# A two-layer decoder on one core: the router's picks, the picked rows' attention and the expert loop rebuilt

## The diff under test

- Picks: `Sel` is built by one VectorE instruction as eight 128x32 pieces; batch b's picks go to the 32 output partitions of b, as column tiles, two accumulation steps instead of eight. `SelT` is two transposes instead of eight, and the rows are put back by matmuls on 32 partitions each.
- The gathered rows are transposed unscaled; the rms factor is applied where the products leave PSUM (with the bias on VectorE, or on ScalarE for v, whose bias is added behind the attention).
- The rotation is two instructions over 512 elements and two over 256, all on VectorE. Pieces of projections, rotations, scores, softmax and output projection follow the new lists `FFN_PE`, `FFN_DVE`, `FFN_ACT`.
- The scaling of layer 0's second part is two instructions for a tile instead of four.
- The experts go in pairs: one copy for the transposed rows of two blocks, three transposes for the hidden columns instead of four, and the 48 last hidden rows of the two blocks stand at partitions 0 and 64 and are multiplied from there. These 48 rows of the weights no longer lie in SBUF for all experts, but are loaded per block (`ld2`).
- The last six blocks use accumulators 0 and 1 only. Accumulator 2 is read first, and all are read in four pieces.
- Layer 1's orders are new, with one more warming matmul.

```diff
+NPAIR = (NB + 1) // 2
+
+ACC = [j % NY for j in range(NB - 6)] + [0, 1, 0, 1, 0, 1]
+NTH = [ACC[:j].count(ACC[j]) for j in range(NB)]
...
+FFN_PE = """qkv.4@0 qkv.5@2 qkv.0@7 qkv.1@3 qkT.16@4 qkT.20@5 qkv.2@6 qkT.0@1 qkv.3@0 fS.0@2 qkT.4@7 qkv.6@3 fS.1@4 qkT.8@5
+    qkv.7@6 fS.2@1 qkT.12@0 fT.0@7 fS.3@2 fT.1@4 fO.0@5 fT.2@1 fW.0@3 fO.1@0 fT.3@7 fO.2@2 fW.1@3 fO.3@4 fW.2@3 fW.3@3"""
+FFN_DVE = """qkv.4 rot.16 qkv.5 rot.20 qkv.0 rot.0 qkv.1 rot.4 qkv.2 rot.8 fS.0 qkv.3 rot.12 fS.1 fN.0 fS.2 fN.1 fS.3 fN.2
+    fO.0 fN.3 fO.2 fW"""
+FFN_ACT = """qkT.16 qkT.20 qkT.0 qkT.4 fS.0 qkv.6 qkT.8 fS.1 qkT.12 fS.2 fT.0 fS.3 fT.1 qkv.7 fT.2 fO.1 fT.3 fO.3"""
+ROTS = (16, 20, 0, 4, 8, 12)
...
-        for j in range(3):
-            add("et", j, banks=[j % 2])
-        add("eu", 0, banks=[2])
-        for j in range(NB + 1):
-            if j + AHEAD < NB:
-                add("ldx", j + AHEAD)
-            if j + 1 < NB:
-                add("eu", j + 1, banks=[2 + (j + 1) % 2])
-            if j < NB:
-                add("eh", j, banks=[4 + j % 2])
-            if j:
-                add("ed", j - 1, banks=[6 + (j - 1) % 2])
-            if j + 3 < NB:
-                add("et", j + 3, banks=[(j + 3) % 2])
+        add("ld2", 0)
+        add("ld2", 1)
+        for q in range(2):
+            add("et", q, banks=[q])
+        for j in range(2):
+            add("eu", j, banks=[2 + j])
+        for q in range(NPAIR + 1):
+            for j in (2 * q + AHEAD, 2 * q + AHEAD + 1):
+                if j < NB:
+                    add("ldx", j)
+            if q + 2 < NPAIR:
+                add("ld2", q + 2)
+            if q:
+                add("ed", q - 1, banks=[5, 6][:len(blocks_of(q - 1))])
+            if q < NPAIR:
+                add("eh", q, banks=[4])
+            if q + 2 < NPAIR:
+                add("et", q + 2, banks=[q % 2])
+            for j in (2 * q + 2, 2 * q + 3):
+                if j < NB:
+                    add("eu", j, banks=[2 + j % 2])
...
+            def ld2(q):
+                if q >= 3:
+                    for u in fills("ed", q - 3):
+                        e.wait_ge(u.full, u.f + 1)
+                for j in blocks_of(q):
+                    r = number(256 + j, (NE - 1) * 48)
+                    rows = slice(64 * (j % 2), 64 * (j % 2) + 48)
+                    e.dma_start(w2[q % 3][rows, :], D["wd2"][bass.ds(r, 48), :]).then_inc(sem(f"w2_{q % 3}"), 16)
 
             def out():
-                for i in range(NY):
-                    e.wait_ge(sem(f"y{i}"), 16 * (NB // NY))
-                    e.dma_start(yb[i], D[f"y{i}"][0:1024, :].rearrange("(t p) n -> p t n", p=128)).then_inc(sem(f"yb{i}"), 16)
+                for i in (2, 0, 1):
+                    e.wait_ge(sem(f"y{i}"), 16 * ACC.count(i))
+                    for q in range(4):
+                        src = D[f"y{i}"][256 * q:256 * q + 256, :].rearrange("(t p) n -> p t n", p=128)
+                        e.dma_start(yb[i][:, 2 * q:2 * q + 2, :], src).then_inc(sem(f"yb{i}_{q}"), 16)
...
-                for t in range(8):
-                    e.wait_ge(sem("sel"), t + 1)
-                    a = mm(u3.t[:, 0:256], Sel[:, t, :], xh[:, t, :], t == 0, t == 7)
-                a.then_inc(u3.full, 1)
+                e.wait_ge(sem("sel"), 1)
+
+                def picks(u, n, src):
+                    for c in range(2):
+                        for b in range(4):
+                            a = mm(u.t[32 * b:32 * b + 32, 0:n], Sel[:, 4 * c + b, :], src(b, c), c == 0, c == 1)
+                    a.then_inc(u.full, 1)
+
+                picks(u3, 256, lambda b, c: xh[:, 2 * b + c, :])
                 e.wait_ge(sem("d_f"), 16)
-                for t in range(8):
-                    a = mm(u4.t[:, 0:128], Sel[:, t, :], rope[:, t % 2, :], t == 0, t == 7)
-                a.then_inc(u4.full, 1)
-                for t in range(8):
-                    a = mm(u5.t[:, 0:4], Sel[:, t, :], scz[:, t, 0:4], t == 0, t == 7)
-                a.then_inc(u5.full, 1)
-                for u, hf in ((u6, 0), (u7, 1)):
-                    for t in range(4 * hf, 4 * hf + 4):
-                        a = tr(u.t[:, (t % 4) * 128:(t % 4) * 128 + 128], Sel[:, t, :])
-                    a.then_inc(u.full, 1)
-
-            def rms(k):
-                u = fill(f"rms{k}")
-                room(u)
-                warm(u.t[:, :], (5, 8)[k - 1])
-                e.wait_ge(sem("xn"), k)
+                picks(u4, 128, lambda b, c: rope[:, c, :])
+                picks(u5, 4, lambda b, c: scz[:, 2 * b + c, 0:4])
...
+            def rms1():
+                u, u3 = fill("rms1"), fills("gather")[0]
+                room(u)
+                e.wait_ge(u3.free, u3.k + 1)
+                for c in range(2):
+                    a = tr(u.t[:, c * 128:c * 128 + 128], xs[:, c * 128:c * 128 + 128])
+                a.then_inc(u.full, 1)
+
+            def selT():
+                u = fill("selT")
+                room(u)
+                warm(u.t[:, :], 2)
+                for c in range(2):
+                    a = tr(u.t[:, c * 128:c * 128 + 128], Sel[:, 4 * c:4 * c + 4, :].rearrange("p k s -> p (k s)"))
+                a.then_inc(u.full, 1)
...
-            def fW():
-                u = fill("fW")
-                room(u)
-                e.wait_ge(sem("d_fo"), 16)
-                for h in range(16):
-                    if h % 4 == 0:
-                        o = fill("fO", h // 4)
-                        e.wait_ge(o.free, o.k + 1)
+            def fW(g):
+                u, o = fill("fW", 0), fill("fO", g)
+                if g == 0:
+                    room(u)
+                    e.wait_ge(sem("d_fo"), 16)
+                e.wait_ge(o.free, o.k + 1)
+                for h in range(4 * g, 4 * g + 4):
                     a = mm(u.t[:, 0:256], oT[:, h, :], fwo[:, h, :], h == 0, h == 15)
-                a.then_inc(u.full, 1)
+                if g == 3:
+                    a.then_inc(u.full, 1)
...
+            def put():
+                us = fills("put")
+                for u in us:
+                    room(u)
                 for c in range(2):
-                    a = mm(u.t[:, c * 256:c * 256 + 256], SelT[:, 2 * b + c, :], xs1, True, True)
-                a.then_inc(u.full, 1)
+                    for b, u in enumerate(us):
+                        rows = slice(32 * b, 32 * b + 32)
+                        a = mm(u.t[:, c * 256:c * 256 + 256], SelT[rows, c, :], xs1[rows, :], True, True)
+                        if c:
+                            a.then_inc(u.full, 1)
...
+            def eh(q):
+                u, h = fill("eh", q), HM[q % 2]
+                for j in blocks_of(q):
+                    w = fill("eu", j)
+                    e.wait_ge(w.free, w.k + 1)
+                if q < 2:
+                    e.wait_ge(sem("hm0"), 2)
+                room(u)
+                for i, at in enumerate((0, 128, 240)[:len(blocks_of(q)) + 1]):
+                    a = tr(u.t[:, i * 128:i * 128 + 128], h[:, at:at + 128])
+                a.then_inc(u.full, 1)
+
+            def ed(q):
+                us, w = fills("ed", q), fill("eh", q)
                 e.wait_ge(w.free, w.k + 1)
-                room(u)
-                for k in range(2):
-                    a = mm(u.t[:, 0:352], xbT[j % 3][:, k, :], w_(j, 352 * k, 352), k == 0, k == 1)
-                a.then_inc(u.full, 1)
-
-            def eh(j):
-                u, w = fill("eh", j), fill("eu", j)
-                e.wait_ge(w.free, w.k + 1)
-                room(u)
-                tr(u.t[:, 0:128], hm[j % 2][:, 0:128])
-                tr(u.t[:, 128:256], hm[j % 2][:, 128:256]).then_inc(u.full, 1)
-
-            def ed(j):
-                u, w = fill("ed", j), fill("eh", j)
-                e.wait_ge(w.free, w.k + 1)
-                room(u)
-                mm(u.t[:, 0:256], hT_[j % 2][:, 0:128], w_(j, 704, 256), True, False)
-                mm(u.t[:, 0:256], hT_[j % 2][:, 128:256], w_(j, 960, 256), False, True).then_inc(u.full, 1)
+                for u, j in zip(us, blocks_of(q)):
+                    room(u)
+                    mm(u.t[:, 0:256], hT_[q % 2][:, 2 * (j % 2), :], w_(j, 704, 256), True, False)
+                e.wait_ge(sem(f"w2_{q % 3}"), 32 * (q // 3) + 16 * len(us))
+                for u, j in zip(us, blocks_of(q)):
+                    rows = slice(64 * (j % 2), 64 * (j % 2) + 48)
+                    mm(u.t[:, 0:256], hT_[q % 2][rows, 1, :], w2[q % 3][rows, :], False, True).then_inc(u.full, 1)
...
-                    own.mark(e.tensor_scalar(rx[:, t, 1:2], rx[:, t, 1:2], 1.0 / 16.0, None, ALU.mult))
-                    again()
-                    a = e.tensor_scalar(z[ic], u.t[:, ic * 256:ic * 256 + 256], mvx[:, t, 0:1], rx[:, t, 1:2],
-                                        ALU.subtract, ALU.mult)
-                    if ic == 0:
-                        own.mark(a)
-                    else:
-                        a.then_inc(u.free, 1)
```

(185 more changed lines are left out.)

300 lines of the change are left out of this document (123 added, 177 removed), and 66 rows, old and new, of the table ORDERS.

## The computation

```python
# layer 0, part 2: cross attention whose weights are the output (no values)
kv  = k_v @ W_k.T + b_k                      # k_v is (4, 256, 64)
sim = (p @ kv) @ kv.T * 256 ** -0.5
sim = (sim - mean) * rsqrt(var + 1e-6) * ln_gamma + ln_beta
out = softmax(sim)

# layer 0, part 3: of each batch, 32 rows are picked by a score
scores = h @ w_router ; idx = sort(top_k(scores, 32))
x = h[b, idx]                                # 128 rows of 256
n = x * rsqrt(mean(x * x) + 1e-6) * ln1_w
q, k, v = n @ wq + bq, n @ wk + bk, n @ wv + bv   # 16 q heads, 8 k and v heads of 128
q, k = q * cos + rotate_half(q) * sin, k * cos + rotate_half(k) * sin
x1 = x + (softmax(causal(q @ k.T / sqrt(128))) @ v) @ wo
x2 = x1 + mlp(rms_norm(x1) * ln2_w)          # silu(. @ w_gate) * (. @ w_up) @ w_down, 1024 wide
out = h with the picked rows set to sigmoid(score) * x2 + (1 - sigmoid(score)) * x

# layer 1, part 3: 28 experts, each row goes to its 6 best
cw = weights of the 6 best of softmax(x @ gate.T), normalised, else 0
for e in range(28):
    y += cw[:, e] * ((silu(x @ wg[e]) * (x @ wu[e])) @ wd[e])      # 256 -> 176 -> 256
```

## The kernel as it stood

| | |
|---|---|
| median of 3 runs | 846.7 us (843.29 to 969.93) |
| profiled execution | 843.79 us, its span 842.0 us |
| TensorE busy, mean granted clock | 730.4 us (87%), 0.929 |
| VectorE busy | 487.9 us (58%) |
| ScalarE busy | 330.9 us (39%) |
| GpSimd busy | 316.8 us (38%) |

### Profiler output for the unedited kernel

The page is one execution under the profiler, slowest core; times in us unless marked ns, Lnnn a source line. Parts: engine busy times, 40 slices in busy tenths (PEclk is TensorE's granted clock), DMA queues, the critical chain, the costliest instruction groups (busy, mean ns, idle before and its releaser), DMA issues.

```text
span 842.0 us, 14852 instructions
## 1 busy us (share of the span) xinstructions
PE 730.4 (87%) x4830; PEld 541.0 (64%) x4837; DVE 487.9 (58%) x1397; ACT 330.9 (39%) x1016; POOL 316.8 (38%) x302
## 2 busy tenths in 40 slices
PE   8898998989878889989898899998529999999990
PEld 6766676767525577767775687665316777777760
DVE  2567648788764836444555566665504555555563
ACT  2465545656310321344344746776102222222220
POOL 3143434454310402022131130514553666666661
PEclk9999999999999999968779999999559999999995
DMA  8999996002041005741211003922675666666747
GB/s 320 298 349 350 349 350 235 1 2 78 31 177 67 0 1 123 169 88 44 61 26 26 2 1 92 407 91 74 259 272 112 114 106 115 106 113 107 113 56 217
DMA packets 83928, 115.79 MB, mean 138 GB/s; under 512 B 6604, under 2 KB 75405, under 8 KB 82830
## 3 DMA queue, kind: packets, MB, share of 16 engines
q1 hardware_dynamic: 70028, 97.94, 36.8%
q0 software_dynamic: 13104, 16.52, 12.6%
q10 hardware_dynamic: 722, 0.37, 0.2%
HBM read 58.18 MB, written 56.63 MB: 136 GB/s over the span
## 4 chain that ended last, share of the span: by engine, by line
PE 24%; POOL 12%; issue 8%; DVE 3%; DMA 3%; ACT 2%; POOLq 0%; SPq 0%; DVEq 0%; ACTq 0%
PE PS L724 18%; POOL y L2532 10%; PE PS L732 6%; POOL xg L2517 2%; DMA y<-fwd,xh 1%; ACT R L2338 1%; DMA yb<-y 1%; DMA y<-fwd,xT 1%; DVE R L1833 0%; ACT R L2070 0%; ACT R L2337 0%; DMA xg<-xr,pos 0%; DMA xh<-xg 0%; ACT xT L2070 0%; DVE R L1879 0%
## 5 line engine op out<-in xcount | busy, mean ns | idle before, releaser
L724 PE MATMUL PS<-W_all,fgu 128*128 x600 | 178.4, 420 | 0.5 <-issue 0.4
L724 PE MATMUL PS<-R 32*128 32x128 f32 (+10 forms) x1196 | 150.7, 372 | 15.2 <-DVE R L1954 3.3
L724 PEld LDWEIGHTS PS<-R 32*128 32x128 f32 (+4 forms) x1196 | 95.1, 190 | 51.9 <-issue 31.5
L724 PEld LDWEIGHTS PS<-W_all,fgu 128*128 128x128 f32 x600 | 102.4, 190 | 21.3 <-issue 1.1
L2070 ACT ACTIVATE R<-PS 128x512 f32<-128x512 f32 (+5 forms) x166 | 81.0, 543 | 85.8 <-PE PS L732 51.4
L732 PE MATMUL PS<-ident,R 128*128 128x128 f32 x606 | 93.6, 299 | 11.8 <-POOL R L2506 2.3
L732 PEld LDWEIGHTS PS<-ident,R 128*128 128x128 f32 x606 | 73.5, 153 | 38.7 <-issue 20.7
L2532 POOL DMA_INDIRECT y<-fwd,xh x45 | 70.1, 1558 | 52.0 <-DVE fwd L2037 51.4
L2016 DVE TENSOR_TENSOR fwd<-PS,fwd 128x176 f32<-128x176 f32 x75 | 25.6, 342 | 83.8 <-ACT fwd L2390 83.8
L2506 POOL TENSOR_TENSOR R<-R 128x1024 f32<-128x1024 f32 x16 | 30.3, 1897 | 115.4 <-DVE R L1835 115.4
L2439 POOL TENSOR_TENSOR R<-R 128x512 f32<-128x512 f32 x44 | 44.9, 1042 | 69.6 <-DVE R L1547 69.6
(11 more groups left out here) (293 smaller groups left out, 1429.5 us busy)
## 6 DMA issues: line engine op xcount, KB each, us to landing
xg<-zrow SPq DMA_DIRECT2D x28, 1088.0 KB, 12.4
xh<-xg SPq DMA_DIRECT2D x45, 136.0 KB, 2.6
W_all<-in_wgu SPq DMA_DIRECT2D x1, 5760.0 KB, 20.3
W_all<-in_wgu SPq DMA_DIRECT2D x1, 5280.0 KB, 27.8
R<-in_wqkv SPq DMA_DIRECT2D x1, 4096.0 KB, 18.1
xT<-xg SPq DMA_DIRECT2D x30, 136.0 KB, 2.5
y<-zrow SPq DMA_DIRECT2D x3, 1152.0 KB, 11.6
scrq<-bqkv SPq DMA_DIRECT2D x12, 256.0 KB, 3.2
```

The costliest lines, as they stand in the source:

```text
L724: return e.matmul(out, l, r, start=start, stop=stop, skip_group_check=True)
```

## On the chip

Change in run time: -3.7%.

The changed kernel took 814.41 us in the median of 10 runs (806.53 to 817.73), the kernel before 845.76 us (median of 10). Two runs of the kernel before, at 969.93 and 2366.15 us, are left out of the ratio, which is 0.9631 with a 95% interval of 0.9593 to 0.9668. The profiled execution took 813.42 us with a span of 811.4 us, 30.6 us less than the span before.

What follows compares the result with a forecast made beforehand. TensorE, always busy in the expert loop, and VectorE in layer 0's third part set the time; gains of 16, 16, 1 and 3 us sum to 36 from 846.7, some returned by waits: 812 us, 8 in 10 between 797 and 827.

Steps and rivals of the forecast that it cites:

- Second part of layer 0: Layer 0's second part: fewer scaling steps give 1 us.
- Picks and the factor behind the projections: Layer 0's third part: square, power and scaling fall out, about 5 us; fewer pick steps, 2 us more.
- Projections and attention: Layer 0's third part: longer VectorE instructions with softmax between, 4 us less; last projection moved under attention, 5 us.
- the output projection: Layer 0's last projection holds VectorE 7.1 us; three quarters move under the attention, 5 us.
- The expert loop: A pair saves 0.33 to 0.54 us by one transpose less and overlapping 48-row products; 12 to 20 us, say 16.
- The forecast's evidence for the row tiles: 16 instructions of 128 columns on different row groups take 0.84 us, one after another twice that: side by side.
- The end: After the loop: reading accumulator 2 early and in pieces gives 3 us, though two accumulators give some back.
- The way to the other side: Expert loop: hidden rows, copy and scatter no longer hide; each pair waits 1 us more, 864 us; slower by over 2%: 0.02.

## Looking back

### Why the prediction was right, and where its terms were wrong

The forecast was 812 us and the changed kernel took 814.4 us, against 845.8 us before. The total is right by luck, because two errors cancel: a gain ten times larger than forecast in layer 0's first two parts, and a gain a third of the forecast one in the expert loop.

**The main cause.** The 30.6 us that the profiled span lost come from three places of like size. Up to the pick of rows, layer 0's first two parts lost 11.0 us (250.0 to 239.0 us); from the pick to the rows put back, layer 0's third part lost 12.5 us; the expert loop and the end lost 8.1 us; layer 1's attentions gave 1.0 us back. The third part's share is read from traces and was not undone on the chip; but it is steady: from the pick to the rows put back six of the seven kernels that have its changes took 62.6 to 62.7 us and one 64.1 us (at a granted clock of 0.86 in its first 10 us), against 75.2 us before. The first of the three places was tested on the chip. With only the old positions of the pieces put back the kernel took 5.5 us more at the same granted clock, with only the old four-instruction scaling 6.0 us more, with both 9.2 us more (7.4 by the only one of its four runs that was not granted 0.91 or less).

**Second part of layer 0: forecast 1 us, measured 11 us in the traces, 9 us at equal clock.** The step that failed was to count the scaling in the last batch alone, where nothing else runs beside it. It saves VectorE 1.3 us in each of four batches (3.1 us became 1.8 us), 5.2 us in all, and with the old scaling put back the kernel took 6.0 us more: every batch counts. The pieces of this part lie between pieces of layer 0's attention, and there VectorE holds TensorE up: an operand waited behind the four scaling instructions, and TensorE stood 1.56 us for it at 133 us, against 0.39 us with two. TensorE's waits for that operand between 100 and 235 us fell from 5.9 to 2.4 us with the shorter scaling, and with the old scaling put back the kernel fell 1.2 us further behind in each of the first three batches. The other half is the new order of the pieces, for which the forecast has no term. It acts ahead of the second part's first batch, which began 4.2 us earlier: from 60 to 120 us TensorE was busy 57.8 instead of 54.6 us. Which of the moved pieces does it was not tried.

**Picks and the factor behind the projections: forecast 7 us, measured 7.3 us.** From the pick to the gathered rows 10.6 became 7.9 us, and from there to the first biased columns 8.4 became 3.7 us. The square, the power and the scaling no longer stand between the rows and their transposes. This mechanism was read right.

**Projections and attention: forecast 9 us, measured 5.2 us.** The VectorE part is nearly right. From the first biased columns to the end of the last softmax multiplication 28.6 us became 25.1 us, 3.5 us less against a forecast of 4. By the traces, though no run undid it alone, a good part of it is that GpSimd no longer rotates beside VectorE. In the kernel before, VectorE's timeline shows the same 256-element instruction at 0.42 us alone and at 0.95 us while GpSimd runs one, and GpSimd's shows 0.9 us there:

```profile
273.12 0.42 DVE L1723 TENSOR_TENSOR R<-R 128x256 f32<-128x256 f32 x1
273.47 0.95 DVE L1724 TENSOR_TENSOR R<-R 128x256 f32<-128x256 f32 x1
```

```profile
273.16 0.98 POOL L2486 TENSOR_TENSOR R<-R 128x256 f32<-128x256 f32 x1
```

Ten of VectorE's instructions were slowed by 0.5 us each, 5 us; against that, two more rotations are VectorE's now. The Trainium skill, SBUF — State Buffer, Summary: rules for kernel authors, states that when a VectorE instruction has two inputs in SBUF and a GpSimd one reads SBUF, the later of them waits for the other; the trace agrees as far as VectorE's takes twice its time.

The step that failed is the output projection: of its four quarters, three were to move under the attention, 5 us. The end of the last softmax to the sum took 11.2 us before and 9.5 us after, 1.7 us less. In the changed kernel only the first quarter had begun when that softmax was through; the second came behind it, and the last two ran in one piece at the very end, when TensorE is full (9.95 of 10 us busy from 276 to 286 us). TensorE's timeline of the changed kernel:

```profile
275.01 1.97 PE L771 MATMUL PS<-fwo,R 128*128 128x256 f32 x8 [0.16 <-DVE R L1817]
...
278.98 1.89 PE L771 MATMUL PS<-fwo,R 128*128 128x256 f32 x8
...
281.57 3.62 PE L771 MATMUL PS<-fwo,R 128*128 128x256 f32 x16
```

Splitting a sum into quarters moves only what is ready while TensorE has time to spare.

**The expert loop: forecast 16 us, measured 4.8 us.** TensorE is busy all the time in both kernels, so the sum over its instructions was the right way. The missing transpose brought its 0.11 us a pair: with the 48-row products replaced by full ones a pair took 4.86 us, against two blocks' 4.97 us. The two 48-row products do run side by side, and fully: put on one row group, a pair took 5.20 us instead of 4.78 us, 0.42 us, where the forecast took 0.22 to 0.43 us. What failed is a term that was left out: entering and leaving the row groups costs 0.34 us a pair (5.20 us on one group of 48 rows against 4.86 us over 128 rows, with as many instructions of as many columns). The row tiles thus bring 0.08 us a pair, 3 us over the loop. So a pair is 0.19 us shorter, 6.6 us over the 34.5 pairs up to the sixth scatter from the end. The loop's start gives 1.4 us of it back: from the first product to the first steady pair it takes 4.5 us instead of 3.1 us. The remaining 0.4 us was not traced.

The forecast's evidence for the row tiles was misread besides. It took 16 instructions of layer 1, 0.84 us together, for row groups of 128 columns. The trace of the kernel before has them at 462.21 us as `128*17`: all 128 rows, in column groups of 17, half of them of 256 columns. They do run side by side, but they say nothing of row groups. A stretch that is on row groups (`32*128`) stands 3 us ahead of them, and the weight load behind it has the same pause of 0.33 us:

```profile
459.19 0.92 PE L724 MATMUL PS<-R 32*128 32x128 f32 x8
...
460.05 0.64 PEld L732 LDWEIGHTS PS<-ident,R 128*128 128x128 f32 x6 [0.33 <-issue]
...
462.21 0.40 PE L724 MATMUL PS<-R 128*17 128x256 f32 x2 [1.29 <-ACT SelT L2070]
```

So a sign of the edge could be seen before the change was made.

**The end: forecast 3 us, measured 3.3 us.** From the sixth scatter from the end to the end of the span 30.6 became 27.3 us. The forecast set it down to reading accumulator 2 early; this is not shown. With three accumulators to the last block, no early read and the reads still in pieces the same stretch took 27.5 us, so the reads in pieces, with 0.7 us from scatters that follow one another faster (10.3 us for the last six starts instead of 11.0), are enough for it, and the early read is paid for by waits of 2.2 and 3.3 us for scatters to land.

**The way to the other side**, that hidden rows and scatters no longer hide behind TensorE, did not come: TensorE was busy 48.0 of 48 us from 662 to 710 us.

### What to carry to other kernels

Price a row-tiled group with its edges: two products of 256 columns side by side saved 0.42 us here and going into the row groups and out cost 0.34 us, so a lone pair between full products hardly pays. A longer run of row tiles between the same two edges was not tried. And look at what a row of the profile says of the shape, rows and columns apart, before taking a price from it. Before counting a side task's instructions only where it ends last, look at what stands behind them in their engine's queue: 1.3 us of VectorE work saved in each of four batches, 5.2 us, came out whole (6.0 us measured), since TensorE waited for the next operand. And test the terms of a forecast, not only its sum: here the sum was within 3 us while one term was too small by 10 us and another too large by 11.

### What the runs showed of the hardware

- The time of a run follows the clock that TensorE was granted, with the same program on the same data: 806.53 us at 0.935 and 817.73 us at 0.914 for the changed kernel, 4.4 us for 0.01 over 50 runs of eight kernels. Medians of four runs differ by this alone: with three accumulators the kernel looked 6 us faster than the changed one, and at equal clock it was 1.4 us.
- TensorE's weight loads do not run ahead of a change between 128 rows and a row group: they paused 0.33 us going in and 0.33 us coming out, and 0.34 us of a pair's 4.78 us were lost by it. Two 48-row products on different row groups overlapped fully (0.63 us for their four instructions, 1.06 us on one group).
- Column groups overlap as well: sixteen instructions over 128 rows and 17 columns each, eight of 256 columns and eight of 128, took 0.84 us, where one after another, at the 0.22 and 0.11 us of one such instruction, they would take 2.6 us (an estimate).
- A VectorE instruction with two inputs in SBUF took 0.95 instead of 0.42 us beside one of GpSimd.
